# Attention and feed-forward layers on eight cores: three score buffers, value products over 128 keys in one PSUM bank, visits of three steps

### What is the reference?

```python
def attention(x):                      # x already normalised; q, k, v: heads of 64
    attn = softmax(einsum('bqhd,bkhd->bhqk', q, k) / 8, axis=-1) * head_mask
    return einsum('bhqk,bkhd->bqhd', attn, v) @ Wo.T + bo

def ffn(x):
    bax = einsum('bser,ero->bseo', einsum('bsd,edr->bser', x, lora_A), lora_B)
    logits = x @ router_w.T + router_b
    masked = where(logits < second_largest(logits), -1e9, logits)
    return x @ base_w.T + base_b + 2.0 * einsum('bse,bseo->bso', softmax(masked), bax)

x = x + attention_a(layernorm(x)); x = x + ffn(layernorm(x))
x = x + attention_b(layernorm(x)); x = x + ffn(layernorm(x))
```

### What does the change do?

- There are three score buffers of two banks; the value products and the filler have one bank each. A score waits for the exponential three steps back.
- The value products multiply 128 keys at once, without row tiles, 8 products a step instead of 16, all into one bank. VectorE no longer adds two halves; its last read of the bank, the division, now sets it free. A step's value products are issued a head at a time.
- A visit issues the scores of three steps (two at the end of each 32), then whatever value products are ready and filler pieces, chosen by a finer model; a value product no longer has to follow the scores directly.
- The first 16 norms and the last 16 are on ScalarE instead of GpSimd (and VectorE); the first ones also use the three buffers of the exponentials.
- The output and feed-forward weights are loaded in pieces spread over period 0 (and 3) instead of in one go.

```diff
@@ schedule
-TURNS = (2, 2, 2, 2)
-PACE = (330, 590, 590, 590)
+VISITS = ((3,) * 10 + (2,)) * 2
+PACE = (330, 600, 600, 600)
 def norm_engine(which, p, t):
-    if (which, p) == ("xT", 0):
-        return "gpsimd" if t % 2 else "vector"
-    return "gpsimd" if (which, p) == ("x2T", 3) else "vector"
+    return "scalar" if (which, p) in (("xT", 0), ("x2T", 3)) else "vector"
...
+    def turn_of(self, last, target, most, late, proj, proj_target):
...
+            due = self.done[("exp", last)] - LEAD <= now and self.waiting[:1] >= [(last - 1, 0)]
+            if due and left < late:
+                break
+            if self.waiting and self.pv_ready() <= now:
+                self.pv()
+                continue
+            if (left > 0 and (self.begun or left > 300) or self.begun and left > -300) and self.step(proj, proj_target):
+                continue
+            goes = self.done[("exp", last)] - LEAD
+            if now < goes and self.spent - begun < most and self.step(proj, proj_target):
+                continue
...
-    s.banks = (0, 1)
+    s.banks = (7,)
...
+    weights = [("wffn", k) for k in range(5)] + [("bst",)] + [("wo_load", k) for k in range(4)]
...
+        if weights and n > 64 and (n - start) // 20 > (n - start - size) // 20:
+            s.add(*weights.pop(0))
...
-    psF = [ctx.enter_context(nc.psum_tensor(n, [128, 512], F32)) for n in ("psF0", "psF1")]
-    psS = [ctx.enter_context(nc.psum_tensor(n, [128, 1024], F32)) for n in ("psA", "psB")]
-    psO = ctx.enter_context(nc.psum_tensor("psO", [128, 1024], F32))
+    psS = [ctx.enter_context(nc.psum_tensor(n, [128, 1024], F32)) for n in ("psA", "psB", "psC")]
+    psO = ctx.enter_context(nc.psum_tensor("psO", [128, 512], F32))
+    psF = ctx.enter_context(nc.psum_tensor("psF", [128, 512], F32))
@@ score
-                if n >= 2:
-                    w.wait_ge(exp_done, n - 1)
+                if n >= 3:
+                    w.wait_ge(exp_done, n - 2)
@@ pv
-                    for a in range(4):
-                        hh, j = a // 2, a % 2
-                        o = p0 + hh * 512 + kt * 256 + j * 128
-                        for r in range(2):
-                            mm = q.matmul(psO[:, r * 512 + a * 65:r * 512 + (a + 1) * 65],
-                                          pbuf[64 * r:64 * r + 64, o:o + 128],
-                                          vaug[64 * r:64 * r + 64, v0 + hh * 65:v0 + (hh + 1) * 65],
-                                          start=(k == 0 and kt == 0 and a == 0), stop=(k == 7 and kt == 1),
-                                          tile_position=(64 * r, 0), skip_group_check=True)
+                    for j in range(2):
+                        a = 2 * hh + j
+                        o = (n % RING) * 1024 + hh * 512 + kt * 256 + j * 128
+                        mm = q.matmul(psO[:, a * 65:(a + 1) * 65], pbuf[:, o:o + 128], vaug[:, v0:v0 + 65],
+                                      start=(k == 0 and kt == 0 and a == 0), stop=(k == 7 and kt == 1),
+                                      skip_group_check=True)
@@ blk
-                q.tensor_copy(osum[:, :], psO[:, 0:260])
-                q.drain()
-                q.tensor_tensor(osum[:, :], osum[:, :], psO[:, 512:772], OP.add).then_inc(o_out, 1)
...
-                q.tensor_tensor(dst, src, rb, OP.mult).then_inc(ao_out, 1)
+                q.tensor_tensor(dst, src, rb, OP.mult).then_inc(o_out, 1)
@@ scalar_program
+            elif name == "norm":
...
+                q.activation(xns_at(*at), x_tile(*at), AF.Identity, bias=nmr[:, i:i + 1],
+                             scale=rstd[:, i:i + 1]).then_inc(norm_act, 1)
```

More of the change, by code:

```diff
@@ L20 @@
 NP = 4
-STEPS = NP * 8 * 8 * 8
+VISITS = ((3,) * 10 + (2,)) * 2
+STEPS = NP * 8 * 64
 RING = 3
@@ L31, with step_at @@
 PIECES = {"q": 8, "k": 8, "v": 32, "bound": 1, "hT": 8, "wo": 8, "ax": 8, "ffn": 9}
[L32 to L39, removed]
+COST = {"q": 216, "k": 216, "v": 55, "bound": 60, "hT": 57, "wo": 216, "ax": 59, "ffn": 216}
+SCORE, PV, SWITCH = 216, 125, 96
+SIGNAL, BACK = 260, 70
+EVICT = {"q": 750, "k": 750, "v": 700, "bound": 400, "hT": 1010, "wo": 690, "ax": 500, "ffn": 690}
+TAKES = {"stats": 1850, "rstd": 1150, "norm": 850, "route": 750, "rexp": 300, "axw": 1150, "most": 700,
+         "tb": 900, "bo": 2300, "bb": 2300, "xload": 6000, "xstore": 0, "xtail": 8000}
+BY = {"stats": "vector", "rstd": "gpsimd", "route": "vector", "rexp": "scalar",
       "axw": "vector", "most": "vector", "tb": "vector", "bo": "gpsimd", "bb": "gpsimd", "xload": "dma",
       "xstore": "dma", "xtail": "dma", "aoT": "turn", "x2T": "turn", "axT": "turn", "xT": "turn"}
-POOL_NORM = 2400
+ACT_NORM = 1250
 TURN_TAKES, TURN_LANDS = 1500, 4000
-TURNS = (2, 2, 2, 2)
-PROJ_END = 62
-PACE = (330, 590, 590, 590)
-MOST = (500, 850, 850, 850)
+PROJ_END = 0.96
+LEAD = 700
+HOLD = 300
+PACE = (330, 600, 600, 600)
+MOST = (1400, 2300, 2300, 2300)
+LATE = (3000, 0, 0, 0)
+def step_at(n):
+    return n // 512, n // 64 % 8, n // 8 % 8, n % 8
 def _tile2(m):
@@ L127, in __init__ @@
         self.spent = 0
+        self.bubble = 0
         self.proj_total = 0
         self.window = 3
+        self.waiting = []
         self.head = {}
@@ L151, in small @@
         else:
-            takes = POOL_NORM if name == "norm" and engine == "gpsimd" else TAKES[name]
+            takes = ACT_NORM if name == "norm" and engine == "scalar" else TAKES[name]
             end = max(self.clock[engine], self.clock["tensor"]) + takes
@@ L163, in norm_slot @@
             return t % DEEP
-        return sum(1 for at in self.norms.slot if at[:2] != ("x2T", 3)) % NORMS
+        if p == 0 and which == "xT":
+            return (0, 1, 4, 5, 6)[t % 5]
+        return sum(1 for at in self.norms.slot if at[:2] not in (("x2T", 3), ("xT", 0))) % NORMS
     def matmuls(self, n):
@@ L187, in matmuls @@
             self.clock[by] = end
-            self.done[(kind,) + at] = end + SIGNAL
+            self.done[(kind,) + at] = end + BACK
             self.begun = None
@@ L192, in score @@
         self.add("score", n)
-        t = max(self.clock["tensor"], self.done.get(("exp", n - 2), 0) + SIGNAL)
         if not self.rowtiled:
-            t += SWITCH
+            self.clock["tensor"] += SWITCH
         self.rowtiled = True
[L197 to L216, removed]
+        t = max(self.clock["tensor"], self.done.get(("exp", n - 3), 0)) + SCORE
@@ new lines, in score, with pv_ready @@
+        self.clock["tensor"] = t
+        start = max(self.clock["scalar"], t + SIGNAL, self.done.get(("pv", n - 3), 0) + SIGNAL)
+        self.bubble += start - self.clock["scalar"]
+        self.clock["scalar"] = start + 1007
+        self.done[("exp", n)] = start + 1115 + BACK
+        self.waiting += [(n, 0), (n, 1)]
+        if n % 64 == 63:
+            self.done[("scored", n // 64)] = t + SIGNAL
+    def pv_ready(self):
+        n, hh = self.waiting[0]
+        t = self.done[("exp", n)]
+        if (n % 8, hh) == (0, 0) and n:
+            t = max(t, self.done[("sum", n // 8 - 1)])
+        return t
@@ new lines, in pv @@
+    def pv(self):
+        n, hh = self.waiting.pop(0)
+        self.add("pv", n, hh)
+        if self.rowtiled:
+            self.clock["tensor"] += SWITCH
+            self.rowtiled = False
+        self.clock["tensor"] += PV
+        if hh:
+            self.done[("pv", n)] = self.clock["tensor"]
+            if n % 64 == 63:
+                self.done[("multiplied", n // 64)] = self.clock["tensor"] + SIGNAL
+            if n % 8 == 7:
+                b = n // 8
+                self.add("blk", b)
+                start = max(self.clock["vector"], self.clock["tensor"] + SIGNAL)
+                self.clock["vector"] = start + 1000
+                self.done[("sum", b)] = start + 1000 + BACK
+                self.done[("blk", b)] = start + 1000 + BACK
@@ L347, in free @@
     def free(self, item):
-        return engine_of(item) != "vector" or self.clock["vector"] <= self.clock["tensor"] + 150
+        if engine_of(item) != "vector":
+            return True
+        now = self.clock["tensor"]
+        if self.begun:
+            left = (PIECES[self.begun[0]] - self.begun[2]) * COST[self.begun[0]]
+            if TAKES[item[0]] > left + HOLD:
+                return False
+        return self.clock["vector"] <= now + 150
     def place_small(self):
@@ L431, in drain, with step @@
             self.take(item, proj)
-    def fill(self, target, proj, proj_target):
+    def step(self, proj, proj_target):
+        if not self.begun:
+            now = self.clock["tensor"]
+            tiles, first = self.candidates(proj)
+            tiles = [(t, i) for t, i in tiles if t <= now]
+            if first and first[0] > now:
+                first = None
+            left = jobs_cost(proj)
+            if first and (self.proj_total - left < proj_target or not tiles):
+                item = first[1]
+            elif tiles:
+                item = tiles[0][1]
+            else:
```

(140 more changed lines are left out.)

54 lines of the change are left out of this document (25 added, 29 removed).

### What did one profiled run look like?

One profiled execution on the slowest core, in us unless ns is written; L12 is line 12 of the kernel. 1 busy time (PEld: TensorE's weight loads), 2 busy tenths in 40 slices (PEclk: granted clock), 3 DMA queues, 4 the chain that ended last, 5 costly groups with the idle time before them and its releaser, 6 DMA issues.

```text
span 2728.0 us, 118420 instructions; the slowest of 8 cores (2692.6 to 2728.0 us)
## 1 busy us (share of the span) xinstructions
PE 2482.4 (91%) x49952; PEld 1652.8 (61%) x49952; DVE 1449.0 (53%) x3302; ACT 2179.0 (80%) x2137; POOL 510.8 (19%) x502
## 2 busy tenths in 40 slices
PE   4858998889999999999999999999899999998887
PEld 2546666666666666666666666666566666665443
DVE  5424544533665666665565656655455455453474
ACT  2859999999887888889888888888788888887600
POOL 6010100000221121210221212210111011111475
PEclk9979999999999999999999999999999999999899
DMA  5362222201144343312333332221422222214443
GB/s 140 53 106 37 49 45 42 42 15 45 22 86 58 62 67 67 66 42 44 63 69 64 71 64 58 70 46 43 99 58 46 66 46 59 60 46 127 96 89 104
DMA packets 237290, 172.58 MB, mean 63 GB/s; under 512 B 203104, under 2 KB 203104, under 8 KB 236384
## 3 DMA queue, kind: packets, MB, share of 16 engines
q0 software_dynamic: 37648, 108.30, 15.8%
q1 hardware_dynamic: 198544, 56.69, 13.4%
q10 hardware_dynamic: 576, 0.02, 0.0%
HBM read 115.95 MB, written 33.55 MB: 55 GB/s over the span
## 4 chain that ended last, share of the span: by engine, by line
PE 68%; ACT 13%; issue 10%; DMA 3%; POOL 2%; DVE 1%; POOLq 1%; DVEq 1%; ACTq 0%; SPq 0%
PE psF L877 14%; PE psO L841 14%; ACT s_pbuf L1104 13%; PE psA L820 9%; PE psB L820 7%; PE psF L873 7%; PE psF L896 7%; PE psF L912 6%; DMA s_xr<-x 1%; POOLq L1269 1%; POOL s_xns L1270 1%; POOL s_wset L1270 1%; PE psF L905 1%; PE psF L918 1%; PE psB L822 1%
## 5 line engine op out<-in xcount | busy, mean ns | idle before, releaser
L1104 ACT ACTIVATE s_pbuf<-psA,s_negb 128x1024 bf16<-128x1024 f32 x1024 | 1141.6, 1115 | 338.0 <-PE psA L822 306.3
L1104 ACT ACTIVATE s_pbuf<-psB,s_negb 128x1024 bf16<-128x1024 f32 x1024 | 1136.7, 1110 | 28.0 <-PE psO L841 20.3
L841 PE MATMUL psO<-s_vaug,s_pbuf 64*128 64x65 bf16 x32768 | 856.0, 191 | 50.3 <-DVE s_osum L1004 25.4
L841 PEld LDWEIGHTS psO<-s_vaug,s_pbuf 64*128 64x128 bf16 x32768 | 799.8, 95 | 95.6 <-issue 60.9
L877 PE MATMUL psF<-s_tok,s_wset 128*128 128x512 bf16 x1992 | 524.9, 385 | 4.2 <-DMA s_tok<-s_xns 2.5
L820 PE MATMUL psB<-s_qt,s_kt 64*128 64x256 bf16 x2048 | 389.3, 270 | 67.8 <-ACT s_pbuf L1104 60.4
L820 PE MATMUL psA<-s_qt,s_kt 64*128 64x256 bf16 x2048 | 400.7, 276 | 27.8 <-ACT s_pbuf L1104 20.4
L822 PE MATMUL psA<-s_qt,s_kt 64*128 64x256 bf16 x2048 | 401.9, 276 | 0.0
L822 PE MATMUL psB<-s_qt,s_kt 64*128 64x256 bf16 x2048 | 396.0, 273 | 0.4 <-issue 0.4
L820 PEld LDWEIGHTS psA<-s_qt,s_kt 64*128 64x128 bf16 x2048 | 115.2, 94 | 367.1 <-issue 341.8
L1002 DVE COPY s_osum<-psO 128x260 f32<-128x260 f32 x256 | 109.6, 428 | 394.2 <-PE psO L841 393.6
(11 more groups left out here) (183 smaller groups left out, 2222.7 us busy)
## 6 DMA issues: line engine op xcount, KB each, us to landing
s_xr<-x POOLq DMA_DIRECT2D x48, 512.0 KB, 5.1
mid<-s_xr POOLq DMA_DIRECT2D x32, 512.0 KB, 3.6
s_tok<-x SPq DMA_DIRECT2D x16, 512.0 KB, 21.1
s_xr<-mid POOLq DMA_DIRECT2D x16, 512.0 KB, 4.0
y<-s_xr POOLq DMA_DIRECT2D x16, 512.0 KB, 3.2
s_tok<-mid POOLq DMA_DIRECT2D x16, 512.0 KB, 5.9
y<-s_tok POOLq DMA_DIRECT2D x16, 512.0 KB, 3.6
s_wset<-wq_a POOLq DMA_DIRECT2D x16, 256.0 KB, 5.6
```

Source lines behind the costliest of these rows:

```text
L841: mm = q.matmul(psO[:, r * 512 + a * 65:r * 512 + (a + 1) * 65], pbuf[64 * r:64 * r + 64, o:o + 128], vaug[64 * r:64 * r + 64, v0 + hh * 6 ...
L1104: q.activation(pbuf[:, (n % RING) * 1024:(n % RING + 1) * 1024], psS[n % 2][:, :], AF.Exp, bias=negb[:, c % 4:c % 4 + 1], scale=0.125).the ...
```

### How fast was the old version?

| | us |
|---|---|
| median of 3 runs | 2721.3 (2720.73 to 2722.27) |
| profiled execution, its own time | 2729.6 |
| its span (slowest core) | 2728.0 |
| busy, TensorE / ScalarE / VectorE / GpSimd | 2482.4 / 2179.0 / 1449.0 / 510.8 |
| spans of the eight cores | 2692.6 to 2728.0 |
| granted TensorE clock, mean of each core | 0.982 to 0.987 |

### What was expected?

TensorE was taken to set the pace between 680 and 2540 us (1781 of 1860 us busy), the exponentials in the first 512 steps. Gains of 105 + 30 + 25 + 5 = 165 us gave 2556 us, range 2490 to 2650.

### Faster or slower?

New time over old: 1.0248, so slower.

The changed kernel takes 2789.9 us (median) against 2722.9 us before: the ratio is 1.0248, 95% interval 1.0237 to 1.0260, so 2.5% slower. (In some executions one die ran at a lower granted clock and took longer; the medians count them, while the ratios and the profiled executions are of undisturbed ones alone.)

A forecast was written before the change was run, and what follows sets the result against it.

The forecast's parts named there:

- Scores no longer wait for a buffer, and the array changes its mode less often, together 0.1 us a step: Beside projections and feed-forward: scores, value products and mode changes fall from 0.63 to 0.53 us a step, 150 us over 1496.
- The new waits take back 45 us of 150: Same stretch: 105 us kept of 150, as fillers wait for one bank's eviction and exponentials come near as a limit.
- The exponentials, at 1.03 us a step, come near as a limit: Same stretch: ScalarE's exponentials, 1.03 us a step, come near as a limit, one reason to keep 105 us of 150.
- A value product over 128 keys takes 0.24 us a step: Attention's value products: 65/128 of the 56 ns of a full-height product, eight times, so 0.24 us a step.
- The strongest counter-case, 56 ns each: Value products can't hide weight loads: 0.45 us a step, 315 us given back, about 2870 us; chance of slower 0.07.
- Weights in pieces give 30 us: A load of x took 38.4 us in the chain with every exponential behind it; pieces take back 30 us.
- Norms on ScalarE give 25 us at the end and 5 at the start: A norm costs 3.78 us on GpSimd, about 1.3 on ScalarE; some 10 tiles give 25 us, the start 5.

### Why was the prediction wrong: the waits came back in another place?

The forecast was 2556 us, 6% faster; measured were 2790 us, 2.5% slower, outside the range of 2490 to 2650.

**The main cause.** The new order puts value products close behind the exponential that they read, in the visit that made their scores. TensorE works in its fixed order, so it stands still there, with filler waiting behind. In periods 1 and 2 it waited 91 ns a step for such exponentials, against 1 before. The old order had the value products of every step behind the scores of two later steps, and those scores waited for the same exponential, as they reused its buffer. The third score buffer took that wait from the scores, and the value products, moved closer at the same time, met it instead. With the value products planned a step later, and a fourth buffer for exponentials that makes room for it, this wait fell to 10 ns and the kernel took 2701.7 us, 88 us less, although the rest of the change stayed (but for one bias tile, which made room), the single filler bank included. About 30 of the 81 ns came back as waits of scores. One number of the planner, by which exponentials end 300 ns later, gave 27 us with no new buffer: 36 us in periods 1 to 3 and 15 at the end, less 28 in period 0. How much of the 88 us the fourth buffer and how much the later order brings was not separated; the buffer alone, without the order, was not run.

**The single filler bank** costs, but is second. Its waits are 65 ns a step against 13. Shortening VectorE's evictions to 64 of 512 columns took away some two thirds of them and left the whole as it was (2788.6 us), as the waits for exponentials rose from 91 to 126 ns. Periods 1 to 3 became 13 us shorter, and 9 us of that were lost at the start to the clearing of the tiles that this run needs. With the value products out of the way the same cut gave about 25 us by the medians; periods 1 to 3 alone became 32 us shorter, and the clearing cost 8. In the kernel before, whose order has scores waiting for two buffers, one filler bank in place of two, with the order planned anew for it, cost 9.6%. So the price of a bank is a matter of the order around it.

Step by step:

- *Scores no longer wait for a buffer, and the array changes its mode less often, together 0.1 us a step.* Most of it is there: 71 ns. The scores' wait fell from 55 ns a step to 9, and changes fell from 0.95 to 0.69 a step at 96 ns each, so by 25 ns. The interval between a 512-column product and a row-tiled score is 312 ns where two such products follow at 216, and so the change is seen to take time. The Trainium skill says the same, on its page TensorEngine Tiling (Array Packing), under Key Properties: changing the tiling mode drains the TensorE; the trace agrees that a change costs time, with 96 ns. Without waits a step went from 1132 to 1105 ns: 27 ns, or 41 us over 1536 steps.
- *The new waits take back 45 us of 150.* This is the step that failed. I counted a wait as gone when its buffer was added, and didn't ask which wait would be next in TensorE's order. The old order had value products two steps behind, where they never waited by themselves; the new one does not. The waits apart from the scores' rose from 55 to 195 ns a step: 140 ns, or 215 us over 1536 steps, an estimate from periods 1 and 2, where I had allowed 45. Of the 140, 90 are value products at their exponential, 52 the filler's bank and 13 the value products' own bank, each good to some 10 ns. In place of 105 us gained, periods 1 to 3 lost 87.
- *The exponentials, at 1.03 us a step, come near as a limit.* They did not become it. (The rows of the kernel before give 1.05 us: 1576 us for 1496 of them.) After the change they took 1602 of 2013 us, 1.04 us a step, and a step took 1.31.
- *A value product over 128 keys takes 0.24 us a step (29 to 30 ns each).* Right: their usual interval is 29 ns, eight a step, 0.232 us. The strongest counter-case, 56 ns each, didn't come true; the kernel became slower on another path. The value products as such cost nothing more than before (16 at 14 ns, 0.224 us).
- *Weights in pieces give 30 us.* The size is right, the cause likely, but it was not run alone. Period 0 went from 591.6 to 554.4 us, and a wait of ScalarE of 20.3 us for value products, behind the late load, is gone. From 100 to 200 us, where that load stood, ScalarE was busy 70.7 us before and 96.9 after, so some 26 of the 37 us lie there; the granted clock of that stretch rose from 0.88 to 1.00. The third score buffer acts in the rest of the period too.
- *Norms on ScalarE give 25 us at the end and 5 at the start.* Wrong, the second step that failed. The start gained 2.4 us. At the end a norm takes 1.24 us in place of 3.78, and the end is 11.8 us longer. The windows behind the last exponential show it, before and then after:

```profile
2596.00:2728.00 132.00, 105.17 (x532) 48.93 (x532) 80.28 (x199) 2.98 (x14) 84.16 (x49) 0.94 0.41 100
```

```profile
2643.50:2787.00 143.50, 106.77 (x522) 51.27 (x532) 80.79 (x201) 17.28 (x26) 42.53 (x50) 0.88 0.36 91
```

GpSimd's work halves, 84 to 43 us, but TensorE was already busy 105 of 132 us, so no more than 27 us was to be had with everything perfect. After the change TensorE has some 35 us idle instead of 27, at a granted clock of 0.88 instead of 0.94. The longest wait of a norm on ScalarE there is 26.7 us, for the scale that GpSimd makes; in the timeline most norms come in two bursts, of five and of four, with such gaps between. With the same norms on ScalarE, the run with exponentials planned 300 ns later has an end of 128.7 us, and the one with value products a step behind 139.3. So the length of the end follows the order more than the engine of the norms, and at best 3 us came of it. Why the order of the end came out so was not tried on the chip and stays open.

The sum of the stages closes: -2.4 - 37.2 + 86.8 + 11.8 = +59 us between the two traces.

### What carries over to other kernels?

In a fixed order on one engine, a wait that you take away can hand its time to the next wait in that order. So ask of each product how far it stands behind its producer: here one step of distance and one more buffer were worth 88 us, and most of the bank's waits, taken away alone, 13 us. Where two engines are each under full (91% and 80% here) and feed each other, look at the distances in the order before you look at the work.

### What did the runs show of the hardware?

- Eight products of 65 columns, each with a weight load of its own of 128 rows and 128 columns, follow each other at 29 ns; the weight load is recorded with 98 ns and is hidden in the stream. The Trainium skill, TensorE: Matmul & The Clock Gate, under LDWEIGHTS, puts a load at its columns over 1.2, so 107 ns for 128, an estimate by that page. As the length of one load the record of 98 ns is near it. The products follow each other faster than that, so the loads overlap.
- The same work on 64-row tiles, two at a time, had 14 ns a product; twice as many of them, so 0.224 against 0.232 us a step. Row tiles brought the value products next to nothing here, as twice the products were needed.
- A norm of 128x1024 (scale and shift, 32-bit in, 16-bit out) took 0.81 us on VectorE, 1.24 us on ScalarE and 3.78 us on GpSimd.
- A trace can lack records of one kind. The first products of two kinds of filler job were missing in four of the eight traces, and counting their time as waits put 27 ns a step on the filler bank that was work. A count of weight loads beside products showed it.
